# Graph block on one core: segment maxima by scans over turned scores, masks for six tiles at once, one-hot compares on VectorE, and keys spread by one product a tile

## The chip, the cores and the metric

One core of one Trainium2 chip runs the whole program. The metric is the device time of one execution in microseconds; lower is better. The kernel before took 2632.53 us in the median of three runs (2624.95 to 2636.48).

The engines in the text: TensorE (PE, matmuls, with PEld for its weight loads), VectorE (DVE), ScalarE (ACT), GpSimd (POOL), SyncE (SP, which issues most transfers). Each works through its own instructions in the order written and waits only on semaphores.

## The reference

The block has 6250 nodes with 256 features and 206,250 directed edges sorted by destination. Three parts are added up: attention over the graph's edges, a dense mixer layer, and a mixture of eight experts.

```python
xn = _layernorm(x, axis=-1)
x = x + _L0_gnn_ref(xn, src, dst, ...) + _L0_mix_ref(xn[None], ...)[0]
x = x + _L0_ffn_ref(_layernorm(x, axis=-1)[None], ...)[0]
# the graph part (every node also has an edge to itself)
q = jnp.tanh(x @ Wq + bq)                     # 25 columns
k = x @ Wk + bk
w = jnp.sum(q[s] * k[d], axis=1) / d_k
wmax = jax.ops.segment_max(w, d, num_segments=N)
ew = jnp.exp(w - wmax[d])
denom = jax.ops.segment_sum(ew, d, num_segments=N)
out = jax.ops.segment_sum((ew / denom[d])[:, None] * x[s], d, num_segments=N)
# the mixer: linear attention, norm, 256 -> 1024 -> 256 with relu, norm
# the experts: softmax router over 8, top 2, gelu MLPs 256 -> 256 -> 256, residual
```

The change touches only the graph part: how `wmax` is found, how it is used, and which engine makes the masks and one-hot matrices. The dense part's work stays as it is, but its instructions stand among the graph part's on the same engines.

## The kernel before, in words

The nodes are cut into 49 blocks of 128. The edges of one block fill at most 36 tiles of 128 edges (`CH`), in six groups of six (`NG`, `GT`). For each block:

- SP loads the tiles' source and destination numbers, and spreads the destinations over all 128 partitions as 16-bit integers (six transfers a block, `spread_dst`).
- POOL gathers one row of 284 floats per edge, 36 indirect transfers a block into one of two halves of `gathered_rows`. A half is free again when the aggregate products of the block two before have read it.
- ACT turns the spread destinations into transposed one-hot matrices in two passes, absolute difference and relu (`e0` to `e5`, L662 and L664).
- PE multiplies each one-hot tile with the block's keys, kept as three bf16 parts of 25 columns: three products a tile into one bank (`k0` to `k5`, L824). DVE multiplies with the gathered queries and sums (L1200, L1203): a score per edge.
- DVE keeps `far_mask`, 0 where an edge belongs to a node and minus 2^100 elsewhere (one instruction a tile, L1186, `t0` to `t5`), adds the scores and takes a running maximum (L1210, L1212), reduces it (`mx`, L1222), has PE turn it (`mt`, L830), and rounds the maximum into two bf16 parts, which PE spreads back to the edges with 36 small products (`me`, L835).
- ACT makes 128x128 weights, exp of mask plus bias, four tiles a stage (`w0` to `w8`, L676); PE adds up weights times gathered rows (`a0` to `a8`, L850); DVE merges in the edge to itself (`mg`, L1253).

The dense stages of a block are `q`, `qphi`, `att`, `attT`, `o`, `x1T` (mixer attention and its norm), `f1a`, `f1b`, `f2a`, `f2b` (the 1024-wide layer, then two norms on DVE: `norm_2_3`), `xmT` (PE turns the result, ACT copies it out of PSUM), `lg` and `rt` (router), `h0` to `h3` and `y0` to `y3` (experts, `s0` to `s3` their sums on DVE).

The order is written by hand: one string, `ORDER`, that every engine goes through, doing whichever stages it has a part in. One pass of it is called a step here. Step s works on the aggregate of block s, the dense part of block s-1, the scores of block s+1, and the last experts of block s-2. `AHEAD` and `FIRST` are the strings for the first two passes, among which the mixer's key-value sums of all blocks are worked off. Before the change many masks of L1186 fill the gaps between the short dependent instructions of the first norm and of the router (`link_rest`, `link_mask`).

## Time and profile before

| | |
|---|---|
| median of the runs | 2632.53 us |
| the profiled execution | 2632.1 us, its span 2630.3 us |
| granted TensorE clock, mean | 0.99 |
| PE busy | 2459.8 us (94%) |
| weight loads (PEld) busy | 2142.3 us (81%) |
| DVE busy | 2099.4 us (80%) |
| ACT busy | 1703.8 us (65%) |
| POOL busy | 1712.3 us (65%) |

PE is busy nearly throughout and could be taken for the only bound. But the chain of work that ended last runs over PE for 35% of the span, ACT for 26% and DVE for 23%: the engines hand work to each other, and each engine's fixed order decides whether the next piece of work is ready in time. POOL's busy time leaves out about 0.3 us between two gathers, which the profile puts down to issue.

### The profile page before, as it was taken

The numbers are of one execution on the slowest core, as the hardware profiler recorded it, in microseconds if no ns is written. First come the engines' busy times: TensorE is split into PE (matmuls) and PEld (weight loads), VectorE is DVE, ScalarE is ACT, GpSimd is POOL, SyncE is SP. The second block draws the span as 40 slices with busy tenths as digits, with TensorE's granted clock in tenths as the row PEclk, the third lists the DMA queues.
The fourth block names the chain that finished last, engine by engine and source line by source line (L and its number), as shares of the span: only waits on it lengthen the run. The fifth ranks groups of instructions, "written<-read, shape, count | busy, mean of one in ns | idle before, by whom it ended". The sixth has DMA issues, their size and how long they took to land.

```text
span 2630.3 us, 57829 instructions
## 1 busy us (share of the span) xinstructions
PE 2459.8 (94%) x19800; PEld 2142.3 (81%) x19801; DVE 2099.4 (80%) x8541; ACT 1703.8 (65%) x4394; POOL 1712.3 (65%) x1781
## 2 busy tenths in 40 slices
PE   6789999999999999999999999999999999999997
PEld 6455888888888888888888888888888888888886
DVE  6445888888888887888888888888887888888864
ACT  5354766766767666667667667676676676676753
POOL 1473677777776776777777767767766777777600
PEclk9989999999999999999999999999999999999998
DMA  8873455555455555555554554554554555555600
GB/s 259 266 257 110 138 141 151 152 143 167 140 142 162 142 146 152 141 148 159 143 163 140 142 162 139 142 161 141 145 159 137 145 161 143 156 146 141 162 12 5
DMA packets 213259, 391.92 MB, mean 149 GB/s; under 512 B 60569, under 2 KB 154913, under 8 KB 212449
## 3 DMA queue, kind: packets, MB, share of 16 engines
q0 software_dynamic: 84848, 257.04, 35.7%
q1 hardware_dynamic: 120144, 116.30, 14.2%
q10 hardware_dynamic: 7968, 14.83, 1.9%
q8 instruction: 159, 2.61, 0.4%
q14 instruction: 140, 1.14, 0.1%
HBM read 366.66 MB, written 21.35 MB: 148 GB/s over the span
## 4 chain that ended last, share of the span: by engine, by line
PE 35%; ACT 26%; DVE 23%; DMA 9%; SPq 4%; issue 3%; DVEq 0%; ACTq 0%
ACT weights L676 10%; DMA onehot_t<-dst_row 8%; PE bank_d L964 7%; PE bank_d L937 7%; PE bank_d L944 7%; ACT onehot_t L662 5%; ACT onehot_t L664 4%; PE bank_d L871 3%; DVE ln_small L1288 3%; DVE max_partial L1212 3%; PE bank_d L812 2%; ACT L720 2%; PE bank_agg L850 2%; ACT h_ff L720 2%; DVE ln_small L1289 2%
## 5 line engine op out<-in xcount | busy, mean ns | idle before, releaser
L572 POOL DMA_INDIRECT gathered_rows<-node_table,src_idx x1764 | 1704.5, 966 | 723.6 <-issue 551.0
L850 PE MATMUL bank_agg<-gathered_rows,weights 128*128 128x257 f32 x3528 | 808.5, 384 | 2.1 <-ACT weights L676 2.1
L850 PEld LDWEIGHTS bank_agg<-gathered_rows,weights 128*128 128x128 f32 x3528 | 670.9, 191 | 97.1 <-issue 2.4
L676 ACT ACTIVATE weights<-far_mask,exp_bias 128x128 f32<-128x128 bf16 x1764 | 544.4, 387 | 146.0 <-PE bank_agg L850 146.0
L1212 DVE SCALAR_TENSOR_TENSOR max_partial<-far_mask,scores,max_partial 128x128 f32<-128x128 bf16 x1470 | 409.7, 347 | 8.4
L964 PE MATMUL bank_d<-xn_t,w_expert 128*128 128x128 f32 x3136 | 384.1, 278 | 4.4 <-ACT h_ff L720 0.3
L1186 DVE TENSOR_SCALAR far_mask<-iota_b,dst_local 128x128 bf16<-128x128 bf16 x1764 | 381.8, 270 | 5.4 <-DVE dst_local L1173 0.2
L964 PEld LDWEIGHTS bank_d<-xn_t,w_expert 128*128 128x128 f32 x3136 | 363.0, 193 | 15.4 <-ACT h_ff L720 9.1
L662 ACT ACTIVATE onehot_t<-onehot_t,node_id 128x768 bf16<-128x768 int16 x294 | 272.8, 928 | 91.6 <-DMA onehot_t<-dst_row 91.6
L664 ACT ACTIVATE onehot_t<-onehot_t 128x768 bf16<-128x768 bf16 x294 | 247.9, 843 | 9.3
L824 PEld LDWEIGHTS bank_scores<-block_keys,onehot_t 128*128 128x128 bf16 x5292 | 173.4, 96 | 64.1 <-issue 54.7
L937 PE MATMUL bank_d<-xn_t,w_ff 128*128 128x128 f32 x1568 | 201.6, 282 | 25.3 <-ACT xn_t L691 25.3
L824 PE MATMUL bank_scores<-block_keys,onehot_t 128*128 128x25 bf16 x5292 | 177.6, 174 | 38.4 <-ACT onehot_t L664 38.1
L720 ACT ACTIVATE h_ff<-bank_d,col_vectors 128x128 f32<-128x128 f32 x588 | 162.4, 377 | 78.0 <-PE bank_d L964 77.4
L937 PEld LDWEIGHTS bank_d<-xn_t,w_ff 128*128 128x128 f32 x1568 | 184.3, 193 | 30.6 <-ACT xn_t L691 30.6
L871 PE MATMUL bank_d<-w_expert,h_ff 128*128 128x256 f32 x784 | 185.3, 379 | 0.0
L944 PE MATMUL bank_d<-w_ff,h_ff 128*128 128x256 f32 x784 | 181.1, 384 | 0.0
L691 ACT ACTIVATE xn_t<-bank_d 128x256 f32<-128x256 f32 x147 | 54.2, 369 | 166.0 <-PE bank_d L892 166.0
L944 PEld LDWEIGHTS bank_d<-w_ff,h_ff 128*128 128x128 f32 x784 | 145.0, 190 | 17.7
L871 PEld LDWEIGHTS bank_d<-w_expert,h_ff 128*128 128x128 f32 x784 | 141.5, 190 | 15.2
L706 ACT ACTIVATE h_ff<-bank_d,col_vectors 128x128 f32<-128x128 f32 x392 | 110.9, 365 | 33.1 <-PE bank_d L937 33.1
L1288 DVE TENSOR_SCALAR ln_small<-ln_small 128x1 f32<-128x1 f32 x441 | 120.1, 272 | 11.0
(200 smaller groups left out, 3085.7 us busy)
## 6 DMA issues: line engine op xcount, KB each, us to landing
onehot_t<-dst_row SPq DMA_DIRECT2D x294, 192.0 KB, 4.2
gathered_rows<-node_table,src_idx POOLq DMA_INDIRECT x1764, 2.9
own_rows<-node_table SPq DMA_DIRECT2D x49, 128.5 KB
block_x<-xn_turned SPq DMA_DIRECT2D x49, 128.0 KB
xn_t_loaded<-xn_turned SPq DMA_DIRECT2D x49, 128.0 KB
block_x<-in_xpad SPq DMA_DIRECT2D x49, 128.0 KB, 2.7
block_x<-node_table SPq DMA_DIRECT2D x49, 128.0 KB, 3.2
out<-result SPq DMA_DIRECT2D x49, 128.0 KB, 4.7
```

What stands on the lines that cost most here:

```text
L572: nc.gpsimd.indirect_dma_start(out=rows[:, par, j, :], out_offset=None, in_=table, in_offset=bass.IndirectOffsetOnAxis(ap=src_i[:, place, ...
L662: nc.scalar.activation(gap, group, ACT.Abs, bias=node_id[:, s:s + 1] if node is None else node).then_inc(G["gap"][0], 1)
L664: nc.scalar.activation(gap, gap, ACT.Relu, bias=1.0, scale=-1.0).then_inc(G["oh"][0], 1)
L676: ins = nc.scalar.activation(wgt[:, j % (RING * PT), :], farm[:, par, j, :], ACT.Exp, bias=ebias[:, par, j:j + 1])
L824: ins = pe.matmul(b_s[:, j * SM:(j + 1) * SM], onehot[:, g * GT + j, :], kcur[:, par, a * SM:(a + 1) * SM], start=(a == 0), stop=(a == 2))
L850: ins = pe.matmul(b_a[:, 0:AGG], wgt[:, j % (RING * PT), :], rows[:, par, j, 0:AGG], start=(j == 0), stop=(j == CH - 1))
L871: ins = pe.matmul(b_y[p][:, e * D:(e + 1) * D], hex_[p][:, e, m, :], s_e2[:, 2 * p + e, m, :], start=(m == 0), stop=(m == 1))
L937: ins = pe.matmul(b_d[1 + half][:, m % 4 * P:(m % 4 + 1) * P], s_w1[:, c, m * P:(m + 1) * P], xt[:, c, :], start=(c == 0), stop=(c == 1))
L944: ins = pe.matmul(b_d[0][:, 0:D], hff[:, m, :], s_w2[:, m, :], start=(m == 0), stop=(m == FC - 1))
L964: ins = pe.matmul(b_d[1 + p % 2][:, (2 * e + m) * P:(2 * e + m + 1) * P], s_e1[:, 2 * p + e, c, m * P:(m + 1) * P], xt[:, c, :], start=(c ...
L1186: return v.tensor_scalar(farm[:, par, j, :], iota_b[:, :], dloc[:, j:j + 1], -BIG, ALU.not_equal, ALU.mult)
L1212: ins = v.scalar_tensor_tensor(mx[:, k, :], farm[:, par, j, :], score[:, j:j + 1], mx[:, k, :], ALU.add, ALU.max)
```

## The change

- `keys`: the three products of 25 columns a tile become one of 78 columns (three key parts, and three parts of the node's score of the edge to itself). The results alternate between two banks. DVE's `group_scores` then multiplies 450 elements instead of 150 (L1200 and L1203 before), sums 450, and sums the three self-score columns.
- The one-hot matrices come from DVE (`compare`, six instructions a block, in place over the spread integers), in two buffers, and no longer from ACT. One transfer a block spreads the destinations instead of six, two steps ahead.
- `mask` makes six tiles in one instruction of 128x768; there is one mask buffer instead of two, and masks hold 1 and 0 (ACT's exp multiplies by minus 2^100).
- The maximum: PE turns the 128x36 scores into 36x128 (`g1`), DVE runs a forward and a backward scan with breaks at segment borders, PE turns the tile ends (`g2`), DVE scans over the tiles, PE turns the carries (`g3`), DVE repeats both scans with them, PE turns the result back (`g4`). `mx`, `mt` and `me` go.
- The weight of the edge to itself goes through the aggregate: a 258th column holds the difference of self score and maximum. After the last aggregate DVE divides it by the weight sum (`self_gap`), ACT takes its exp (`self_weight`, both in stage `mg`), and DVE merges (`mh`).
- `ORDER` is rewritten. The dense stages keep their order; the graph stages between them move.

```diff
-ORDER = """xt t0 q qphi w0 y2 w1 e0 s2 att y3 w2 s3 a0 attT nb t1 k0 e1 w3 a1 o w4 t2 a2 w5 e2 a3 w6 a4 c x1T w7 t3
...
+ORDER = """e0 q qphi w0 y2 e1 w1 s2 att e2 y3 w2 s3 br a0 attT e3 k0 w3 a1 o e4 k1 w4 a2 k2 e5 w5 a3 k3 w6 a4 k4 x1T w7 a5 k5
+           f1a g1 f1b w8 g2 f2a g3 f2b g4 a6 f0 a7 f1 a8 mg xmT f2 lg mh h0 rt f3 h1 h2 f4 y0 cT h3 f5 cb2 s0 y1 s1""".split()
...
             def keys(s, par, G, g):
                 pe.wait_ge(G["oh"][0], at(G["oh"], s, g + 1))
-                if g >= 1:
-
-                    pe.wait_ge(G["ku"][0], at(G["ku"], s, g))
+                if g >= 2:
+
+                    pe.wait_ge(G["ku"][0], at(G["ku"], s, g - 1))
                 for j in range(GT):
-
-                    for a in range(3):
-                        ins = pe.matmul(b_s[:, j * SM:(j + 1) * SM], onehot[:, g * GT + j, :],
-                                        kcur[:, par, a * SM:(a + 1) * SM], start=(a == 0), stop=(a == 2))
+                    ins = pe.matmul(b_s[g % 2][:, j * KEYS:(j + 1) * KEYS], onehot[:, par, g * GT + j, :], kcur[:, par, :],
+                                    start=True, stop=True)
                 ins.then_inc(G["ke"][0], 1)
...
+            def turn_scores(s):
+                pe.wait_ge(M["sc"][0], at(M["sc"], s))
+                pe.transpose(t_scores, score[:, :], identf[:, :]).then_inc(M["t1"][0], 1)
...
             def weight_parts(s, par, first):
-                return {f"w{q}": (lambda q=q: weights(s, par, M, q, first)) for q in range(NP)}
+                def self_weight():
+                    act.wait_ge(M["ts"][0], at(M["ts"], s))
+                    nc.scalar.activation(sm[:, par, 5:6], sm[:, par, 4:5], ACT.Exp).then_inc(M["es"][0], 1)
+
+                return {**{f"w{q}": (lambda q=q: weights(s, par, M, q, first)) for q in range(NP)}, "mg": self_weight}
...
+            def mask(g, G, replaced=None):
+                tiles = slice(g * GT, (g + 1) * GT)
...
+                v.tensor_tensor(farm[:, tiles, :], iota_b[:, :].unsqueeze(1).broadcast_to([P, GT, P]),
+                                dloc[:, tiles].unsqueeze(2).broadcast_to([P, GT, P]), ALU.not_equal).then_inc(G["far"][0], 1)
+
+            def compare(s, par, place, h, node, G, g):
+                dve.wait_ge(G["dst"][place], h * 16 + 16)
...
+                v.tensor_scalar(onehot[:, par, g * GT:(g + 1) * GT, :].rearrange("p a b -> p (a b)"),
+                                spread[par][:, g * GT * P:(g + 1) * GT * P], node, None, ALU.is_equal).then_inc(G["oh"][0], 1)
+
+            def group_scores(s, par, place, h, G, g, link):
...
+                if G is M:
+                    v.tensor_reduce(start[:, tiles], found[:, :, 3 * SM:KEYS], AX.X, ALU.add)
+                v.tensor_tensor(prod, found[:, :, 0:3 * SM].rearrange("p t (a k) -> p t a k", a=3),
+                                rows[:, par, tiles, CQ:CQ + SM].unsqueeze(2).broadcast_to([P, GT, 3, SM]),
+                                ALU.mult).then_inc(G["ku"][0], 1)
+                dve.wait_ge(G["ku"][0], at(G["ku"], s, g + 1))
+                ins = v.tensor_reduce(score[:, tiles], pflat[:, :].rearrange("p (t k) -> p t k", t=GT), AX.X, ALU.add)
...
+                def tile_scans():
+                    dve.wait_ge(M["t1"][0], at(M["t1"], s))
+                    link(v.tensor_tensor_scan(fwd[:, :], brk[:, 0:P], t_scores, -BIG, ALU.add, ALU.max))
+                    v.tensor_tensor_scan(bwd[:, ::-1], brk[:, 1:P + 1][:, ::-1], fwd[:, ::-1], -BIG, ALU.add,
+                                         ALU.max).then_inc(M["f0"][0], 1)
...
+                def bias():
+                    dve.wait_ge(M["t4"][0], at(M["t4"], s))
+                    link(v.tensor_tensor(start_max[:, :], start[:, :], t_max_e, ALU.max))
+                    v.tensor_tensor(rows[:, par, :, D + 1], start[:, :], start_max[:, :], ALU.subtract)
+                    v.tensor_tensor(ebias[:, par, :], score[:, :], start_max[:, :], ALU.subtract).then_inc(M["eb"][0], 1)
+                    dve.wait_ge(M["eb"][0], at(M["eb"], s))
...
+                def self_gap():
+                    _, _, link, close = chain_of(dve, M["gap"], s)
+                    dve.wait_ge(M["wu"][0], at(M["wu"], s))
+                    link(v.tensor_scalar(c(0), b_a[:, D:D + 1], 0.5, None, ALU.max))
+                    link(v.reciprocal(c(1), c(0)))
+                    close()
+                    v.tensor_tensor(c(4), b_a[:, D + 1:D + 2], c(1), ALU.mult).then_inc(M["ts"][0], 1)
```

PE's rows from the end of `f2b` to the router's logits, before: L944 is `f2b`, L850 the aggregate's groups of four tiles, L824 a group of keys, L892 `xmT`, L954 `lg`.

```order
L944 MATMUL bank_d<-w_ff,h_ff 128x256 x3
L850 MATMUL bank_agg<-gathered_rows,weights 128x257 [waits m_weights_ready]
L850 MATMUL bank_agg<-gathered_rows,weights 128x257 x3
...
L824 MATMUL bank_scores<-block_keys,onehot_t 128x25 [waits m_keys_used,m_onehot_ready]
L824 MATMUL bank_scores<-block_keys,onehot_t 128x25 x17
L892 MATMUL bank_d<-ident_f,block_rows 128x128 [waits d_xm_ready]
L892 MATMUL bank_d<-ident_f,block_rows 128x128
L954 MATMUL bank_d<-w_router,xn_t 128x8 [waits d_xm_t_ready]
```

Four such groups of L850 stand there before (`a5` to `a8`). In the changed kernel the same stretch of PE reads as follows; L988 is `f2b`, L878 `g4`, L894 the aggregate, L936 `xmT`, L998 `lg`.

```order
L988 MATMUL bank_d<-w_ff,h_ff 128x256 x3
L878 MATMUL bank_max<-ident_f,backward_max 128x36 [waits m_segment_max_ready]
L894 MATMUL bank_agg<-gathered_rows,weights 128x258 [waits m_weights_ready]
L894 MATMUL bank_agg<-gathered_rows,weights 128x258 x3
L894 MATMUL bank_agg<-gathered_rows,weights 128x258 [waits m_weights_ready]
L894 MATMUL bank_agg<-gathered_rows,weights 128x258 x3
L894 MATMUL bank_agg<-gathered_rows,weights 128x258 [waits m_weights_ready]
L894 MATMUL bank_agg<-gathered_rows,weights 128x258 x3
L936 MATMUL bank_d<-ident_f,block_rows 128x128 [waits d_xm_ready]
L936 MATMUL bank_d<-ident_f,block_rows 128x128
L998 MATMUL bank_d<-w_router,xn_t 128x8 [waits d_xm_t_ready]
```

One group of the aggregate and the group of keys have moved ahead of this stretch; one small turn has come in.

DVE in the same stretch of the changed kernel: L1467 is the last instruction of `norm_2_3` (its result is what `xmT` turns), L1294 to L1296 are `g4`, L1242 masks, L1313 to L1316 `self_gap`, L1473 the router's first instruction.

```order
L1467 TENSOR_SCALAR block_rows<-block_rows,ln_small 128x256 [waits d_dve_chain]
L1469 TENSOR_TENSOR block_rows<-block_rows 128x256 [waits d_xm_ready]
L1294 TENSOR_TENSOR start_and_max<-start_scores,bank_max 128x36 [waits m_segment_max_turned]
L1295 TENSOR_TENSOR gathered_rows<-start_scores,start_and_max 128x36 [waits m_dve_chain]
L1296 TENSOR_TENSOR exp_bias<-scores,start_and_max 128x36
L1242 TENSOR_TENSOR far_mask<-iota_b,dst_local 128x768 [waits m_weights_ready,m_exp_bias_ready]
L1242 TENSOR_TENSOR far_mask<-iota_b,dst_local 128x768 [waits m_weights_ready]
L1313 TENSOR_SCALAR softmax_cols<-bank_agg 128x1 [waits m_weights_used]
L1314 RECIPROCAL softmax_cols<-softmax_cols 128x1 [waits m_self_gap_chain]
L1316 TENSOR_TENSOR softmax_cols<-bank_agg,softmax_cols 128x1 [waits m_self_gap_chain]
L1242 TENSOR_TENSOR far_mask<-iota_b,dst_local 128x768 [waits m_weights_ready]
L1473 TENSOR_REDUCE router_small<-bank_d 128x1 [waits d_logits_ready]
```

And ACT there, changed kernel: L701 is `w8`, L708 the new `self_weight`, L717 the copy of `xmT`'s result, L738 the router's exp.

```order
L701 ACTIVATE weights<-far_mask,exp_bias 128x128 [waits m_weights_used]
L701 ACTIVATE weights<-far_mask,exp_bias 128x128 x3
L708 ACTIVATE softmax_cols<-softmax_cols 128x1 [waits m_self_gap_ready]
L717 ACTIVATE xn_t<-bank_d 128x256 [waits d_xm_transposed]
L738 ACTIVATE router,router_small<-bank_d,router_small 128x8 [waits d_logit_max_ready]
```

Before, the instruction ahead of the copy was a pass of one-hot work (L664), and the exp of the edge to itself (L669) stood at the start of the step, ahead of `w0`.

DVE after the first norm, changed kernel: L1453 is the norm's result, L1456 to L1459 its tail, L1249 a compare, L1258 to L1263 the scores of groups 1 and 2; `m_keys_used`, which PE's later key groups wait for, is raised by L1259.

```order
L1453 SCALAR_TENSOR_TENSOR block_rows<-block_rows,ln_small,row_vectors 128x256 [waits d_dve_chain]
L1456 TENSOR_TENSOR block_rows<-block_rows,row_vectors 128x256 [waits d_x1_ready]
L1457 RECIPROCAL inv_sum<-aggregate 128x1
L1458 SCALAR_TENSOR_TENSOR block_rows<-aggregate,inv_sum,block_x 128x256 [waits d_dve_chain]
L1459 TENSOR_TENSOR block_rows<-block_rows,row_vectors 128x256 [waits d_dve_chain]
L1249 TENSOR_SCALAR onehot_t<-onehot_t,node_id 128x768 [waits m_dst_spread0]
L1258 TENSOR_REDUCE start_scores<-bank_scores 128x6 [waits m_rows_gathered0_1,m_keys_spread]
L1259 TENSOR_TENSOR score_products<-bank_scores,gathered_rows 128x450
L1263 TENSOR_REDUCE scores<-score_products 128x6 [waits m_keys_used]
L1258 TENSOR_REDUCE start_scores<-bank_scores 128x6 [waits m_rows_gathered0_2,m_keys_spread,m_dve_chain]
```

Before, PE's second group of keys stood behind `x1T`, so the scores of group 1 were taken only after the norm's result had been turned; now the first five groups of keys stand on PE ahead of `x1T`.

## Rows read from the trace of the kernel before

**Rows 1.** Groups of instructions, whole span: busy us, mean ns, idle before and releaser.
```profile
L572 POOL DMA_INDIRECT gathered_rows<-node_table,src_idx x1764 | 1704.5, 966 | 723.6 <-issue 551.0
L662 ACT ACTIVATE onehot_t<-onehot_t,node_id 128x768 bf16<-128x768 int16 x294 | 272.8, 928 | 91.6 <-DMA onehot_t<-dst_row 91.6
```

**Rows 2.** Merges of the aggregate: durations min/median/max, first and last start.
```profile
L1253 DVE SCALAR_TENSOR_TENSOR aggregate<-own_rows,softmax_cols,bank_agg x48: 473/477/483, 295.4 to 2563.6; 128x257 f32<-128x257 f32 x48
```

**Rows 3.** Stretches: length, busy of PE PEld DVE ACT POOL, PE clock, DMA.
```profile
400.00:2400.00 2000.00, 1916.42 (x16127) 1699.91 (x16126) 1682.47 (x6937) 1357.03 (x3516) 1438.92 (x1489) 1.00 0.53 149
2580.00:2600.00 20.00, 13.81 (x66) 11.09 (x64) 7.74 (x27) 3.04 (x10) 0.00 (x0) 0.74 0.02 7
```

**Rows 4.** PE's waits, 400 to 2400 us: total, times, longest.
```profile
PE bank_scores L824 <- ACT onehot_t L664: 35.3, 39, 2.6
PE bank_d L937 <- ACT xn_t L691: 21.3, 41, 0.5
```

**Rows 5.** Timeline of PE in one step: start, length, instructions, idle before.
```profile
1130.13 1.04 PE L835 MATMUL bank_max<-shift_parts,onehot_t 128*128 128x2 bf16 x36
1131.03 1.14 PE L906 MATMUL bank_d<-xn_t_loaded,w_mix_q 128*128 128x128 f32 x8
...
1148.78 2.05 PE L937 MATMUL bank_d<-xn_t,w_ff 128*128 128x128 f32 x16 [0.53 <-ACT xn_t L691]
...
1156.98 7.10 PE L850 MATMUL bank_agg<-gathered_rows,weights 128*128 128x257 f32 x32
1163.91 0.60 PE L824 MATMUL bank_scores<-block_keys,onehot_t 128*128 128x25 bf16 x18
1164.37 0.42 PE L892 MATMUL bank_d<-ident_f,block_rows 128*128 128x128 f32 x2
1165.26 0.61 PE L954 MATMUL bank_d<-w_router,xn_t 128*128 128x8 f32 x4 [0.47 <-ACT xn_t L691]
```

**Rows 6.** Timeline of DVE in the same step.
```profile
1137.57 2.36 DVE L1186 TENSOR_SCALAR far_mask<-iota_b,dst_local 128x128 bf16<-128x128 bf16 x12
...
1146.90 0.42 DVE L1362 TENSOR_TENSOR block_rows<-block_rows,row_vectors 128x256 f32<-128x256 f32 x1
1148.30 0.31 DVE L1200 TENSOR_TENSOR score_products<-bank_scores,gathered_rows 128x150 f32<-128x150 f32 x1
...
1157.18 0.42 DVE L1369 TENSOR_TENSOR block_rows<-bank_d,block_rows 128x256 f32<-128x256 f32 x1 [1.19 <-PE bank_d L944]
1160.47 0.49 DVE L1371 SCALAR_TENSOR_TENSOR block_rows<-block_rows,ln_small 128x256 f32<-128x256 f32 x1
1164.04 0.42 DVE L1375 TENSOR_TENSOR block_rows<-block_rows 128x256 f32<-128x256 f32 x1
```

**Rows 7.** DVE groups, shapes apart, whole span: busy us, mean ns.
```profile
L1186 DVE TENSOR_SCALAR far_mask<-iota_b,dst_local 128x128 bf16<-128x128 bf16 x1764 | 381.8, 270 | 5.4 <-DVE dst_local L1173 0.2
L1200 DVE TENSOR_TENSOR score_products<-bank_scores,gathered_rows 128x150 f32<-128x150 f32 x294 | 91.4, 311 | 45.4 <-PE bank_scores L824 42.1 <-issue 2.7
L1222 DVE TENSOR_REDUCE max_rows<-max_partial 128x128 f32<-128x768 f32 x49 | 72.8, 1486 | 1.7
```

**Rows 8.** Timeline of PE: long gaps and the products behind them.
```profile
1041.93 0.64 PE L824 MATMUL bank_scores<-block_keys,onehot_t 128*128 128x25 bf16 x18 [2.55 <-ACT onehot_t L664]
1042.41 3.35 PE L850 MATMUL bank_agg<-gathered_rows,weights 128*128 128x257 f32 x8
1476.00 0.60 PE L824 MATMUL bank_scores<-block_keys,onehot_t 128*128 128x25 bf16 x18 [2.48 <-ACT onehot_t L664]
1476.45 1.98 PE L850 MATMUL bank_agg<-gathered_rows,weights 128*128 128x257 f32 x8
2564.70 5.60 PE L964 MATMUL bank_d<-xn_t,w_expert 128*128 128x128 f32 x48
2606.75 0.69 PE L892 MATMUL bank_d<-ident_f,block_rows 128*128 128x128 f32 x2 [6.88 <-DVE block_rows L1373]
2608.78 7.10 PE L964 MATMUL bank_d<-xn_t,w_expert 128*128 128x128 f32 x48
```

536 lines of the change are left out of this document (274 added, 262 removed).

## The prediction

> **What bounds the kernel now.** I read the page's shares first, then the period of the steps, then a step's timeline on each engine. The merge of the aggregate comes once a step: from 295.4 to 2563.6 us in 47 steps, so 48.26 us a step [rows 2]. PE is busy for 1916.4 of 2000 us in the steady stretch [rows 3], which is 46.2 us a step and leaves 2.0 us of idle time. Of that, 0.85 us a step is a wait for the one-hot matrices from ACT (35.3 us over some 41 steps), 0.5 us a wait for the first norm's copy [rows 4], and 0.47 us a wait for the copy of `xmT`'s result [rows 5]. POOL needs 966 + about 310 ns per gather (551.0 us of issue over 1764) [rows 1], 36 times: 45.9 us a step. So two floors lie just under the period. PE's idle time is short only because its graph work lies where the dense part makes it wait: after `f2b` DVE takes from 1157.18 to 1164.04 for two norms [rows 6], and PE fills that with four groups of the aggregate and one of keys, 1156.98 to 1164.37 [rows 5]. What the change is worth depends on whether such fillings remain.
>
> **What it saves.** A group of keys takes PE 0.46 us (1163.91 to 1164.37 [rows 5]), 18 pairs of load and product of 25.5 ns. Six products of 78 columns are unknown: between six such pairs, 0.15 us, and 78 columns at the 0.92 ns a column of the 128-column fp32 products (1148.78 to about 1150.66 for 16), 0.43 us. I take 0.25: 1.3 us a step saved (0.2 to 1.9). `me` goes with 0.9 us (1130.13 to 1131.03 [rows 5]), `mt` with 0.2; the six small turns of `g1` to `g4` cost 0.4 together at the 0.11 us of a 128-column turn (L892, two in about 0.22). Net 2.0 us of PE's work. The 258th column is nothing. ACT loses two passes a group, 928 ns for the first [rows 1], some 10 us a step; its wait for the spread destinations and PE's 0.85 us wait for it go too. That gives time only where ACT is waited for.
>
> **What DVE gets.** Its rate on plain fp32 operands is (420 - 311)/(256 - 150), about 1.05 ns an element [rows 6, 7], with about 0.15 us fixed. The score product of 450 elements then takes 0.63 us, its sum 0.62, the new small sum 0.2: 1.5 us a group with the gaps, against 0.7 before. For a compare (two-byte in and out, one scalar) the nearest row is L1186, 270 ns alone and at most 0.2 us in a run of 12 for 128 elements [rows 6, 7]; less the fixed part that is some 0.25 ns an element, so 0.35 us; the upper end is the fp32 rate, 0.95. For a mask (two tensor operands of 768 elements) the ends are the same, 0.35 and 0.95 us. I take 0.9, since every operation with two tensors in the trace runs at the slow rate. The Trainium skill speaks to this: "Vector Engine (DVE) Microarchitecture Reference", section 5.1, gives two-byte operands of a two-source operation two elements a cycle, but found one element read again and again as such a source to run at one, which is how `dst_local` is read here. By its faster rule a mask would be near 0.5 us and the step 0.8 us shorter than my sum. The scans have no row: 0.3 us at the fp32 rate, 0.5 at the slowest rate of the trace (L1222, 768 elements in 1486 ns [rows 7]). Each pair stands under at least 1.8 us of PE's dense products (`f1b`, `f2b`), so either end costs nothing. In sum DVE loses about as much as it gains (36 masks, 36 maxima and L1222 go, some 19 us; the new work is about 20 us) and is no bound as a total. Its places are.
>
> **Where the order makes PE wait.** Four places, each a difference of two sums.
>
> A. `f2b` to `xmT`. DVE's result comes at 1164.04 - 1156.98 = 7.06 us after PE's last product of `f2b` [rows 5, 6]. PE now has three groups of the aggregate, 3 x 1.73 (6.93 us for four [rows 5]) = 5.2, and one turn, 0.1. It waits 1.75 us.
>
> B. `xmT` to `lg`. Before, PE's logits start 0.89 us after its turn (1164.37 to 1165.26), 0.47 of it idle [rows 5]. Now ACT's copy is queued behind `self_weight`, which waits for DVE's `self_gap`, and that stands behind L1469 (0.35), `g4` (0.65, three of 0.2 with gaps), two masks (1.8) and its own three (0.5): 3.3 us after the norm's result. With ACT's exp 0.25, the copy 0.3 and passing 0.1 the logits start at 3.95; after the turn's 0.2 PE idles 3.7 us. With fast masks it is 2.7. Everything of the router and the experts hangs behind it, and nothing of the aggregate is left to fill it.
>
> C. `k3` on PE waits until DVE has used group 1's scores. DVE takes those only after the whole first norm: 3.29 us (1157.18 to 1160.47 for the same chain [rows 6]), 0.5 for L1453, 1.4 for the tail (1146.90 to 1148.30 [rows 6]), a compare 0.35, sum and product 0.85, passing 0.2 to start: 6.6 us after `o`. PE has `k1`, `a2`, `k2`, `a3`: 4.0 us. It waits 2.6 us (2.5 to 3.2 by the price of the compare).
>
> D. `g1`. From group 1's product DVE has 0.65 + 1.5 + 0.35 + 3 x 1.5 = 7.0 us to the last scores, PE 2 x 1.73 + 0.2 + 1.9 + 0.75 for three small groups of keys: 6.3. It waits 0.7.
>
> Elsewhere (`y2` behind the experts' sums, 0.3) it stays near what it was. The wait before `f1a` is now covered by `a5` and `k5`. So the step is 48.26 - 2.0 (work) - 0.85 - 0.5 - 0.45 (idle replaced) + 1.75 + 3.7 + 2.6 + 0.7 = 53.2 us.
>
> **The clock.** A long gap costs twice. In the tail, after PE had idled 6.88 us before `xmT`, the granted clock is at its lower level of 1.2 GHz for a while (0.74 as the mean of 2580 to 2600 us, where similar gaps stand [rows 3]): 48 expert products take 7.10 us instead of 5.60, and the turn takes 0.69 instead of 0.42 [rows 5, 8]; with the logits it is 2.1 us. After 2.55 us of idle time eight products of the aggregate took 3.35 us, after 2.48 us 1.98 [rows 8]. Between A's wait and B's, 5.5 us, PE does 0.2 us of work, so I add 2.1 us there. C's 2.6 us lies where the rows show both; a fall there would cost 1.4 and be swallowed half by D. I add nothing. The step becomes 55.3 us. What the Trainium skill says in "TensorE: Matmul & The Clock Gate" (longer idle gaps between bursts bring the halved rate back) agrees with the rows.
>
> **The sum.** Steps 1 to 47 have all four places; in step 0 and the last nothing or little of it applies. 47 x (55.3 - 48.3) = 329 us. Before the steady stretch ACT is freed of 12 groups of one-hot work and PE of some key products, but two compares more on the integer list and some short DVE instructions come in: -5 us. From the profiled execution's 2632 us (its own time 2632.1 us, span 2630.3; the median is 2632.5, the same) that gives 2956 us; I say 2955.
>
> **The rivals.**
> 1. The same waits, but the clock holds: 47 x (53.2 - 48.3) = 230, so 2857 us. For it: 1476.00, a gap of 2.48 us without a fall [rows 8]. Against: the gap here is twice as long. 0.25, with fast masks (2820 us) included.
> 2. The clock falls at C too, or stays low longer than in the tail, and compares cost 0.95 us: 2 to 3 us more a step, 3050 to 3100 us. 0.13.
> 3. The engine loads decide, not the places: PE's work falls to 44.2 us a step, and POOL's 45.9 us becomes the period. That is faster: 2632 - 47 x 2.4 = 2520 us. It takes over once A, B and C together stay under about 1.7 us. For it: PE's 94%. Against: A alone is 1.75 and follows from rows alone, and B cannot be under 2 us at the cheapest masks. 0.05.
> 4. POOL's gathers slow down beside DVE's longer operations. They have some 9 us of slack a step at 55 us, so this changes nothing.
>
> **How the numbers follow.** Forecast 0.55, rivals as given, 0.02 for something near no change (gains of 5 us on one side of the waits and none of the gaps). What a measurement can tell from no change is about 0.5%, 13 us. The range goes from rival 1 with fast masks, a little below, to the lower part of rival 2: 2800 to 3070 us. Faster 0.05, same 0.02, slower 0.93.
>
> **What would show it.** Merges about 55 us apart. On PE: a wait of 1.7 us before L936 on DVE L1467, of about 3.7 before L998 on ACT L717, of 2.6 before L848 on DVE L1259, and of under 1 before L864. On ACT: L708 waiting for L1316, and L717 right behind it. L1242 near 0.9 us, L1249 near 0.35, L1259 near 0.63. Expert products at half rate behind L998, and a granted clock well under 0.99. POOL waits for PE once a step. It is wrong if L998 follows L936 within 2 us, or if PE's busy share stays over 90%.

## The result and the profile after

The changed kernel takes 2999.03 us in the median of four runs (2993.37 to 3002.43), the kernel before 2634.29 us in the median of four beside them: a ratio of 1.139, 95% interval 1.1357 to 1.1424. It is slower, and inside the range. The profiled execution took 2993.37 us with a span of 2991.4 us. One execution of the first run below took 4170.20 us, in a slow state with a granted clock of 0.581 that no other execution here was in; the median given there counts it, the ratio does not.

The page after, where it answers to the table of before (busy us, share of the span, instructions; granted TensorE clock by slice), and its group of gathers (busy us, mean ns, idle before and releaser; [rows 1]):

```profile
PE 2548.3 (85%) x14755; PEld 2163.0 (72%) x14756; DVE 2047.0 (68%) x6252; ACT 1239.9 (41%) x3806; POOL 1740.8 (58%) x1782
PEclk6799999999999999999999999999999999999998
L606 POOL DMA_INDIRECT gathered_rows<-node_table,src_idx x1764 | 1732.4, 982 | 1029.0 <-issue 547.1
```

Every engine's share fell. PE has fewer instructions and is still busy 88 us longer than before (2459.8), because the mean granted clock fell from 0.99 to 0.917. In the steady stretch [rows 3] PE is busy for 1733.6 of 2000 us instead of 1916.4, at a clock of 0.93 instead of 1.00:

```profile
400.00:2400.00 2000.00, 1733.60 (x10300) 1495.17 (x10301) 1419.94 (x4337) 837.10 (x2616) 1268.05 (x1291) 0.93 0.47 129
1237.00:1241.00 4.00, 4.00 (x23) 3.08 (x20) 3.32 (x9) 0.00 (x0) 3.09 (x4) 0.57 0.50 125
```

The period, from one instruction that comes once in each of the 49 steps (minimum/median/maximum duration, first and last start; the same instruction started at 278.4 and 2589.7 before):

```profile
L1457 DVE RECIPROCAL inv_sum<-aggregate x49: 152/155/158, 285.9 to 2950.1; 128x1 f32<-128x1 f32 x49
```

Over 48 steps that is 55.50 us a step against 48.15 by the same count before. 48 times 7.35 us is 353 us; the other 8 us of the 361 lie before the first of them. All periods below are counted in this way.

PE's waits from 400 to 2700 us (total, times, longest), and below them what the other engines wait for; [rows 4] is the answer to compare:

```profile
PE bank_d L998 <- ACT xn_t L717: 135.0, 41, 3.4
PE bank_scores L848 <- DVE score_products L1259: 105.1, 42, 2.5
PE bank_d L936 <- DVE block_rows L1467: 52.8, 41, 1.3
PE bank_agg L915 <- DVE block_rows L1405: 15.0, 41, 0.4
...
POOL gathered_rows L606 <- PE bank_agg L894: 400.2, 41, 11.1
```

These are B (3.3 us a step), C (2.5), A (1.3), and the wait before `y2` (0.4). POOL, which before had an almost full step, waits some 10 us a step for its buffers. PE's timeline in one step (start, length, instructions, idle before) shows what stands behind two of the waits:

```profile
1202.39 0.44 PE L936 MATMUL bank_d<-ident_f,block_rows 128*128 128x128 f32 x2 [1.28 <-DVE block_rows L1467]
1206.13 0.78 PE L998 MATMUL bank_d<-w_router,xn_t 128*128 128x8 f32 x4 [3.30 <-ACT xn_t L717]
1206.76 7.07 PE L1008 MATMUL bank_d<-xn_t,w_expert 128*128 128x128 f32 x48
...
1236.81 0.37 PE L848 MATMUL bank_scores<-block_keys,onehot_t 128*128 128x78 bf16 x6 [2.50 <-DVE score_products L1259]
1237.02 3.66 PE L894 MATMUL bank_agg<-gathered_rows,weights 128*128 128x258 f32 x8
...
1244.80 0.27 PE L864 MATMUL bank_max<-ident_f,scores 128*36 128x128 f32 x1
```

The 48 expert products took 5.60 us at the higher clock level [rows 8] and take 7.07 here; the eight products of the aggregate behind C took 1.98 and take 3.66, at a granted clock of 0.57 (the window 1237 to 1241 above), which lies at the lower of the two levels, 1.2 GHz. Over the 47 steps that have both gaps in full, the 48 products take 7.69 us in the mean and never 5.60; the eight take 2.83, between 1.98 in 15 steps and 3.67. The outcomes come in turn: from the step at 457 us on, the eight take 1.98, about 2.85 and 3.66 us in one step after the other, and the 48 have a cycle of three as well, though the gaps ahead of them are the same in every step to 0.02 us. `g1` (L864) waits for nothing.

DVE and ACT at B, from both timelines, show the queue that the prediction described:

```profile
1202.37 0.44 DVE L1469 TENSOR_TENSOR block_rows<-block_rows 128x256 f32<-128x256 f32 x1
...
1203.28 1.83 DVE L1242 TENSOR_TENSOR far_mask<-iota_b,dst_local 128x768 bf16<-128x768 bf16 x2
...
1205.41 0.16 DVE L1316 TENSOR_TENSOR softmax_cols<-bank_agg,softmax_cols 128x1 f32<-128x1 f32 x1
...
1205.60 0.20 ACT L708 ACTIVATE softmax_cols<-softmax_cols 128x1 f32<-128x1 f32 x1 [11.88 <-DVE softmax_cols L1316]
1205.71 0.37 ACT L717 ACTIVATE xn_t<-bank_d 128x256 f32<-128x256 f32 x1
```

PE had turned the block by 1202.8. ACT's copy of it (L717) starts at 1205.71, right behind the small exp of the self edge (L708), which waited for DVE's last of three small instructions (L1316) behind two masks of six tiles.

### The profile page after: what moved, and what is told of

It is laid out like the page before. It is cut to its first block, busy times and chain, and to the rows that moved or that the text cites. A ratio compares the mean times of both kernels' runs of the same rounds, so it can differ in the third digit from the quotient of the medians.

```text
span 2991.4 us, 44565 instructions
## 1 busy us (share of the span) xinstructions
PE 2548.3 (85%) x14755; PEld 2163.0 (72%) x14756; DVE 2047.0 (68%) x6252; ACT 1239.9 (41%) x3806; POOL 1740.8 (58%) x1782
## 4 chain that ended last, share of the span: by engine, by line
PE 66%; DVE 27%; issue 3%; DMA 2%; ACT 1%; SPq 0%; DVEq 0%; ACTq 0%
PE bank_d L1008 15%; PE bank_agg L894 14%; PE bank_agg L915 6%; PE bank_d L988 6%; PE bank_d L981 6%; PE bank_d L915 6%; DVE ln_small L1395 4%; DVE far_mask L1242 3%; PE bank_d L838 3%; DVE ln_small L1396 2%; DVE ln_small L1384 2%; PE bank_scores L848 2%; DVE block_rows L1405 2%; PE bank_d L998 2%; PE bank_d L970 1%
## 5 line engine op out<-in xcount | busy, mean ns | idle before, releaser
L894 PE MATMUL bank_agg<-gathered_rows,weights 128*128 128x258 f32 x3528 | 891.9, 403 | 2.9 <-ACT weights L701 2.9
L894 PEld LDWEIGHTS bank_agg<-gathered_rows,weights 128*128 128x128 f32 x3528 | 677.2, 199 | 99.7 <-ACT weights L701 3.7
L701 ACT ACTIVATE weights<-far_mask,exp_bias 128x128 f32<-128x128 bf16 x1764 | 550.9, 391 | 135.7 <-PE bank_agg L894 135.7
L1008 PE MATMUL bank_d<-xn_t,w_expert 128*128 128x128 f32 x3136 | 471.0, 322 | 0.0
L1008 PEld LDWEIGHTS bank_d<-xn_t,w_expert 128*128 128x128 f32 x3136 | 460.7, 237 | 6.3
L1242 DVE TENSOR_TENSOR far_mask<-iota_b,dst_local 128x768 bf16<-128x768 bf16 x294 | 269.9, 956 | 3.5
L708 ACT ACTIVATE softmax_cols<-softmax_cols 128x1 f32<-128x1 f32 x49 | 9.9, 203 | 568.2 <-DVE softmax_cols L1316 568.2
L848 PEld LDWEIGHTS bank_scores<-block_keys,onehot_t 128*128 128x128 bf16 x1764 | 101.1, 101 | 184.4 <-DVE onehot_t L1249 135.2
L848 PE MATMUL bank_scores<-block_keys,onehot_t 128*128 128x78 bf16 x1764 | 114.8, 203 | 125.0 <-DVE score_products L1259 117.5
L717 ACT ACTIVATE xn_t<-bank_d 128x256 f32<-128x256 f32 x147 | 55.6, 378 | 340.5 <-PE bank_d L936 340.5
L988 PE MATMUL bank_d<-w_ff,h_ff 128*128 128x256 f32 x784 | 194.7, 391 | 0.0
L1263 DVE TENSOR_REDUCE scores<-score_products 128x6 f32<-128x450 f32 x294 | 182.8, 622 | 10.0
L1259 DVE TENSOR_TENSOR score_products<-bank_scores,gathered_rows 128x450 f32<-128x450 f32 x294 | 181.0, 616 | 0.0
L998 PE MATMUL bank_d<-w_router,xn_t 128*128 128x8 f32 x196 | 45.6, 343 | 156.2 <-ACT xn_t L717 156.2
L998 PEld LDWEIGHTS bank_d<-w_router,xn_t 128*128 128x128 f32 x196 | 41.0, 291 | 168.0 <-ACT xn_t L717 168.0
```

The costliest lines, as they stand in the source:

```text
L701: ins = nc.scalar.activation(wgt[:, j % (RING * PT), :], farm[:, j, :], ACT.Exp, bias=ebias[:, par, j:j + 1], scale=-BIG)
L848: ins = pe.matmul(b_s[g % 2][:, j * KEYS:(j + 1) * KEYS], onehot[:, par, g * GT + j, :], kcur[:, par, :], start=True, stop=True)
L894: ins = pe.matmul(b_a[:, 0:n], wgt[:, j % (RING * PT), :], rows[:, par, j, 0:n], start=(j == 0), stop=(j == CH - 1))
L988: ins = pe.matmul(b_d[0][:, 0:D], hff[:, m, :], s_w2[:, m, :], start=(m == 0), stop=(m == FC - 1))
L1008: ins = pe.matmul(b_d[1 + p % 2][:, (2 * e + m) * P:(2 * e + m + 1) * P], s_e1[:, 2 * p + e, c, m * P:(m + 1) * P], xt[:, c, :], start=(c ...
L1242: v.tensor_tensor(farm[:, tiles, :], iota_b[:, :].unsqueeze(1).broadcast_to([P, GT, P]), dloc[:, tiles].unsqueeze(2).broadcast_to([P, GT, ...
```

## Experiments: what the long waits cost

**Filling B's gap with products that nothing needs.** This separates idle time from the clock that follows it, since the wait stays.

```diff
 def p_logits():
+    for _ in range(7):
+        pe.matmul(b_e[:, 0:D], s_w2[:, 0, 0:P], s_w2[:, 0, :], start=True, stop=True)
```

> Edit: seven fp32 products more (128x256, from weights that are there anyway, into a bank that is free then) on TensorE right behind the turn of xmT's result, ahead of the wait for ScalarE's copy. They are worth 3.0 us at 0.43 us each and fill the 3.3 us in which TensorE idles there. The outputs stay the same. Theory: the wait costs twice, once as idle time and once as a lower granted clock behind it (the 48 expert products of L1008 take 7.07 us there against 5.60 in the kernel before). With the gap filled the logits start when they did, the wait before L998 falls from 3.3 to under 0.6 us, L1008 x48 goes back to about 5.6 us and the first logits from 0.78 to about 0.55 us: about 1.9 us a step less, 47 x 1.9 = 90 us, so about 2910 us. Rival: the clock there doesn't hang on the gap (it is the load of the step as a whole, or it falls in the gap before k3 and stays down): then the products stay at 7.07 us and the time stays at 2999 us, or grows by the 0.2 to 0.5 us a step by which the filling overshoots.

Measured: 2887.52 us, ratio 1.098 (1.0958 to 1.1002), 111 us faster with more work. PE's timeline:

```profile
1220.84 0.44 PE L936 MATMUL bank_d<-ident_f,block_rows 128*128 128x128 f32 x2 [1.32 <-DVE block_rows L1469]
1221.11 3.19 PE L997 MATMUL bank_extra<-w_ff 128*128 128x256 f32 x14
1224.59 0.61 PE L1000 MATMUL bank_d<-w_router,xn_t 128*128 128x8 f32 x4 [0.29 <-ACT xn_t L717]
1225.06 5.60 PE L1010 MATMUL bank_d<-xn_t,w_expert 128*128 128x128 f32 x48
```

The logits still start 3.75 us after the turn, and the 48 products are at 5.60 us in all 47 steps seen. The period fell from 55.50 to 53.17 us. The clock behind B costs 2.3 us a step, and it hangs on the gap.

**Filling C's gap too**, with five more products ahead of the keys of group 3:

> Edit: the kernel after with both long gaps filled by products that nothing needs: seven ahead of the logits as in the first run, and five (2.15 us) ahead of the keys of group 3. All of the kernel's own work and order stay, and so do its outputs. Theory: this is the kernel after with all of its waits and none of the clock's falls. The run with one gap filled kept a granted clock of 0.974 and still had the fall behind k3 in some steps; with both filled the clock stays at 0.99, eight products behind k3 take 1.98 us in every step, and the time is 2999 less the clock's whole share: 10 to 45 us under the 2887.5 of the run with one gap filled, so 2840 to 2880 us. That is where the first rival of the prediction stood (2857 us), and the step is then near the 53.2 us that was summed without the clock. Rival: the fall behind k3 has nothing to do with its gap: the same 2887 us, or up to 10 us more.

Measured: 2840.08 us, ratio 1.0777 (1.0759 to 1.0795), 52.22 us a step. The granted clock of the steady stretch is 1.00 and the eight products behind C take 1.98 us in all 45 steps seen, as the theory said:

```profile
1235.05 0.37 PE L851 MATMUL bank_scores<-block_keys,onehot_t 128*128 128x78 bf16 x6 [0.35 <-DVE score_products L1264]
1235.26 1.98 PE L897 MATMUL bank_agg<-gathered_rows,weights 128*128 128x258 f32 x8
```

So the clock costs 55.50 - 52.22 = 3.3 us a step, 159 us of the whole: 2.3 behind B and 1.0 behind C. The rest of the loss, 2840 - 2634 = 206 us, is waits less work saved.

**self_weight behind the copy on ACT**, by its stage name alone:

```diff
-return {**{f"w{q}": (lambda q=q: weights(s, par, M, q, first)) for q in range(NP)}, "mg": self_weight}
+return {**{f"w{q}": (lambda q=q: weights(s, par, M, q, first)) for q in range(NP)}, "mh": self_weight}
```

> Edit: ScalarE's exp of the edge to itself (self_weight) moves from the stage mg to mh, that is behind its copy of xmT's result and behind the logits' part, nothing else. Theory: the wait before L998 is ScalarE's queue; the copy then comes right behind the turn and the wait falls from 3.3 to about 0.5 us. But the router's part on VectorE stands behind the same masks, so TensorE waits again before the routed products (h2): some 2 us of the wait come back there. The period falls by 0.5 to 2.5 us (with or without the clock's fall), so 2880 to 2975 us. Rival: the queue on ScalarE is the whole of it and nothing else is late: the wait goes with 2.8 us and the clock's fall with it, 4.9 us a step, about 2770 us.

Measured: 2864.6 us, ratio 1.0906 (1.0888 to 1.0924). PE's waits:

```profile
PE bank_scores L848 <- DVE score_products L1259: 110.3, 44, 2.5
PE bank_d L1008 <- ACT h_ff L746: 68.8, 43, 2.0
PE bank_d L936 <- DVE block_rows L1467: 56.0, 43, 1.4
PE bank_d L998 <- ACT xn_t L717: 20.4, 43, 0.5
```

The wait before L998 is 0.47 us, as before the change, and 1.6 us a step come back before `h2` (L1008), which waits for ACT's gelu. ACT's queue explains that one too: in the timeline its router step (L738) waits 3.28 us for DVE's L1473, and the gelu stands behind it. DVE comes to L1473 only behind the masks. So the place in ACT's queue is the cause of B's wait as it stood, and the masks keep 1.6 us of it alive elsewhere. The period fell by 2.5 us, to 53.01: 1.2 of waits, and 1.3 that is left for the clock. In the step looked at, 32 products ahead of the new gap take 3.82 us and 16 behind it 2.05, and some of what follows is slower again. The median came out 15 us below the range given; the profiled execution, at 2879.04 us, is the slowest of the five.

**The three masks behind the router**, self_weight left where it is (`g4 a6 a7 a8 mg xmT lg mh h0 rt f0 f1 f2 f3`):

> Edit: the order alone; the three masks f0, f1 and f2 stand behind the router (rt) and no longer between g4 and lg. self_weight stays ahead of the copy. Theory: VectorE's two masks of 0.96 us are what holds self_gap; without them the wait before L998 falls from 3.3 to about 1.5 us, and the router is no longer behind f2: 1.8 us a step less if the clock still falls, about 4 if it holds: 2810 to 2915 us. Rival: the masks only move the wait: the maxima's VectorE work at h2 or the aggregate's end stands behind them instead, and the time stays within 30 us of 2999.

Measured: 2869.99 us, ratio 1.0924 (1.0905 to 1.0942). B's wait is 1.55 us and nothing new appears among PE's waits. The 48 products take 5.60 us in 16 of 47 steps and mostly 7.23 in the others.

```profile
PE bank_d L998 <- ACT xn_t L717: 66.8, 43, 1.7
```

Both halves of B's cause are thereby seen, each alone: without the masks 1.55 us are left, without the queue place 0.47 and the part that comes back.

**Both at once** (`xmT mg lg mh`, masks behind `rt`):

> Edit: the order alone: xmT and its copy ahead of mg, the masks f0 to f3 behind the router. Theory: with nothing ahead of the copy on ScalarE and nothing of the masks ahead of the router on VectorE, the wait before L998 falls to about 0.5 us as in the run that moved self_weight alone, and the 1.90 us that came back there before the routed products (h2) goes too. The clock holds. 5 us a step less than the 55.8 of the kernel after: 50.8, 47 x 5 = 235, about 2765 us. Rival: the wait before h2 is not the masks but the router's own chain of short VectorE instructions; then it stays at 1.9 us and the time stays at about 2865 us.

Measured: 2781.94 us, ratio 1.0568 (1.0546 to 1.059), 50.95 us a step. The wait before L998 is 0.47 us, and there is none before `h2`. The clock did not hold everywhere: the first eight steps show 5.60 us for the 48 products, and then 38 in a row show 7.23, all of them behind the same gaps of 1.3 us (A) and 0.5 us, while the products behind C's 2.5 us were at full speed in most.

**Group 1's scores ahead of the first norm**, against C:

```diff
-w3 a1 o e4 k1 w4 a2 k2 e5
+w3 a1 e4 k1 o w4 a2 k2 ot e5
```

Here `ot` is the last part of `norm_1`, from the addition of L1456 on, and the rest of the order stays.

> Edit: the order alone, and the last two instructions of the first norm as a stage of their own: the scores of group 1 (k1) stand ahead of the first norm on VectorE and the norm's tail behind those of group 2. Theory: k3 waits on TensorE (2.5 us before L848) because VectorE takes group 1's scores only behind the whole first norm, and the clock falls behind that wait (eight products L894 take 3.66 us instead of 1.98). Then the wait goes with 2.5 us, the clock's 1.6 us with it, and some 0.7 us come back before x1T: 3.4 us a step less, about 2840 us. Rival 1: the clock doesn't hang on this gap: only 1.8 us a step less, about 2915 us. Rival 2: x1T becomes late by as much as k3 was: no change, 2990 to 3010 us.

Measured: 2944.06 us, ratio 1.1207 (1.1188 to 1.1225): 55 us instead of the 160 expected, and less than the first rival gave. C's wait fell from 2.50 to 0.46 us (now before `k5`), 1.1 us came back before `g1`, and the timeline shows where the clock's part went:

```profile
1220.08 0.37 PE L848 MATMUL bank_scores<-block_keys,onehot_t 128*128 128x78 bf16 x6 [0.46 <-DVE score_products L1259]
...
1223.44 0.29 PE L864 MATMUL bank_max<-ident_f,scores 128*36 128x128 f32 x1 [1.14 <-DVE scores L1263]
...
1240.30 1.02 PE L998 MATMUL bank_d<-w_router,xn_t 128*128 128x8 f32 x4 [3.29 <-ACT xn_t L717]
1241.17 8.33 PE L1008 MATMUL bank_d<-xn_t,w_expert 128*128 128x128 f32 x48
```

The 48 products behind B now take 8.30 us in the mean instead of 7.69, and the logits 1.02 instead of 0.78. What the clock costs behind one gap depends on more than that gap: on what stands elsewhere in the step, or on the step's length, which changes with it. No run tells the two apart. The expectation added the clock's cost up gap by gap, and that was its fault.

**Both of B and C**, and then `a5` behind `f2b` for A as well:

> Edit: the order of the run before (xmT ahead of mg, masks behind the router) and group 1's scores ahead of the first norm. Theory: what a wait costs on the clock hangs on the other waits of the step: moving the scores alone brought 55 us where 2.5 us of wait and 1.6 us of clock were at stake in each step, because the expert products behind the copy then took 8.33 us instead of 7.07. With the waits behind xmT gone as well, moving the scores brings its 0.9 us of idle time (2.5 less the 0.46 and 1.14 that came back) and no more clock than is still lost: 48 to 50 us a step, 2640 to 2730 us. Rival: the gains add as if each stood alone (5 and 4.1 us a step): 46.7 us a step, about 2570 us.

> Edit: as the run before, and four tiles of the aggregate (a5) behind f2b instead of before f1a, which gives TensorE the fourth group while VectorE takes the two norms, as in the kernel before. Theory: the 1.3 us wait before L936 goes; 0.5 to 0.9 us of it come back before f1a, where a5 covered the first norm's copy. 0.4 to 0.8 us a step less than the run before, 20 to 40 us. If TensorE then no longer waits anywhere for over 1 us, the gathers of GpSimd (36 a step, 45.9 us) end the step, and the time doesn't fall under 2540 us. Rival: before f1a as much comes back as goes: the same time as the run before.

Measured: 2699.48 us (1.0257, 1.0232 to 1.0282) and 2686.82 us (1.0198, 1.0176 to 1.0219). The first holds: with B closed, moving the scores brings 82 us instead of 55, and the 48 products, at 8.30 us there, are at 5.60 in 24 of 47 steps and at 7.23 in the others, nearly always by turns. The second brought 13 us instead of 20 to 40: A's wait went, but the keys of group 5 wait 2.3 us for DVE, and the 16 products of `f1a` behind them take more than 2.03 us in 19 of 47 steps, up to 3.63 (2.02 in the run before it). A block of the aggregate covers one gap only, and it was covering this one.

## Experiments: a version that beats both

**The maximum's stages later** (`k5` behind `f1a`, `g1` ahead of `f2b` and `g2` behind it, `g3` behind the router, `g4` behind `h2`, all from the last order above):

> Edit: the order alone, from the last of the runs that moved stages (2687 us): the last group of keys (k5) goes behind f1a, and the maximum's stages later: g1 ahead of f2b, g2 behind it, g3 behind the router, g4 behind h2. Theory: in that run TensorE waits 2.34 us for VectorE's scores of group 3 before k5 and 0.71 us before g1, with products at the lower clock behind the first. Both waits go, and some 0.8 us come back before f1a for the first norm's copy: 2.2 us a step less, and 0.3 to 1 us of the clock: 2540 to 2590 us, which is less than the kernel before takes. GpSimd's 36 gathers of a block (45.9 us a step) then leave at most 1 us. Rival 1: the wait moves on: VectorE has as much to do between the first norm and f1b wherever the stages stand, and the maxima now hold up the router: 2640 us or more. Rival 2: GpSimd's gathers decide first, at more than 46 us a step beside the 8 waits of their buffers: 2600 us or more.

Measured: 2640.12 us, ratio 1.0038 (1.002 to 1.0055), 48.11 us a step. The time fits both rivals. The second is the one that the gathers bear out: 36 of 1.037 us and 0.30 us between two are 48.1 us, the step itself. PE's longest wait, 2.0 us a step before `g1`, is for DVE's scores, and DVE waits for gathered rows. The two waits, and the timelines of POOL and DVE:

```profile
PE bank_max L864 <- DVE scores L1263: 84.1, 43, 5.4
DVE start_scores L1258 <- DMA gathered_rows<-node_table,src_idx: 111.1, 43, 6.0
```
```profile
1227.52 2.72 POOL L606 DMA_INDIRECT gathered_rows<-node_table,src_idx  x1 [0.30 <-issue]
1230.54 1.12 POOL L606 DMA_INDIRECT gathered_rows<-node_table,src_idx  x1 [0.30 <-issue]
1231.97 1.43 POOL L606 DMA_INDIRECT gathered_rows<-node_table,src_idx  x1 [0.30 <-issue]
1233.70 0.95 POOL L606 DMA_INDIRECT gathered_rows<-node_table,src_idx  x1 [0.30 <-issue]
```
```profile
1226.75 2.66 DVE L1242 TENSOR_TENSOR far_mask<-iota_b,dst_local 128x768 bf16<-128x768 bf16 x3
...
1229.89 2.69 DVE L1242 TENSOR_TENSOR far_mask<-iota_b,dst_local 128x768 bf16<-128x768 bf16 x3
```

A gather takes 0.95 us. Of the 146 that start inside a mask, 94 take over 1.3 us, up to 3.45; one that started inside a scan 0.3 us ahead of a run of masks took 3.77. The first one shown ends at 1230.24, 0.83 us after its run of masks ended at 1229.41; the third at 1233.40, 0.82 us after 1232.58. DVE now waits 2.6 us a step for gathered rows. To separate the masks from the transfers beside them, one order (the one above with `f0` moved up between `g1` and `f2b`) was run with both forms of the mask:

```diff
-dloc = sb("dst_local", [P, CH], BF16)
+dloc = sb("dst_local", [P, CH])
...
-v.tensor_tensor(farm[:, tiles, :], iota_b[:, :].unsqueeze(1).broadcast_to([P, GT, P]),
-                dloc[:, tiles].unsqueeze(2).broadcast_to([P, GT, P]), ALU.not_equal).then_inc(G["far"][0], 1)
+for j in range(g * GT, (g + 1) * GT):
+    ins = v.tensor_scalar(farm[:, j, :], iota_b[:, :], dloc[:, j:j + 1], None, ALU.not_equal)
+ins.then_inc(G["far"][0], 1)
```

The single form takes each tile's numbers as a scalar, in four bytes; the wide form reads them as a second tensor.

> Edit: the order of the last run with one mask group (f0) moved up between g1 and f2b, and each mask of 768 columns made again by six operations of one tile each (one tensor and one scalar, 128x128), as the kernel before made them. Theory: in the last run the period is set by GpSimd, whose gathers take 0.95 us alone but up to 3.8 us when they start inside a run of the wide masks (one took 2.72 us over three masks from 1226.75 to 1229.41), 2.6 us a step in all. With short single operations the gathers pass between them as they do in the kernel before (mean 966 ns): the mean of a gather goes from 1045 to about 970 ns, GpSimd's step from 48 to 46 us, and the wait of VectorE for the gathered rows (2.6 us a step) goes. VectorE pays 1.9 us more for the masks (36 of 0.2 against six of 0.89). 46 to 47.5 us a step, 2545 to 2610 us, below the kernel before. Rival 1: the slow gathers come from the transfers that the order puts beside them, not from the masks: 2630 to 2650 us, and the mean of a gather stays at 1045 ns. Rival 2: VectorE's 1.9 us fall on the path before TensorE's combine turn (y1) or xmT: gathers fast, time 2620 to 2700 us.

> Edit: the same order as the run beside it, with the wide masks (128x768, two tensors). It differs from that run in the masks' form alone, and from the run of 2640 us in the place of f0 alone. Theory: gathers stay slow beside the masks, since these hold something that GpSimd needs while it makes its transfers; the time stays at 2620 to 2645 us, and every gather above 1.3 us starts inside a mask. Rival: if transfers were the cause, both runs have the same gathers and differ by VectorE's 1.9 us a step at most, this one the faster.

Measured: with single masks 2537.34 us, ratio 0.9635 (0.9612 to 0.9658), 45.92 us a step; with wide masks 2584.80 us, ratio 0.9815 (0.9793 to 0.9838), 46.90 us a step. The gathers of the three runs, wide masks in the order of 2640 us, single masks, wide masks in the same order as those:

```profile
L606 POOL DMA_INDIRECT gathered_rows<-node_table,src_idx x1764 | 1828.8, 1037 | 604.9 <-issue 541.3
```
```profile
L606 POOL DMA_INDIRECT gathered_rows<-node_table,src_idx x1764 | 1714.9, 972 | 610.8 <-issue 561.7
```
```profile
L606 POOL DMA_INDIRECT gathered_rows<-node_table,src_idx x1764 | 1769.7, 1003 | 606.3 <-issue 536.4
```

The masks' form decides, not the transfers: 31 ns a gather times 36 are 1.1 us a step, and the periods differ by 0.98. That holds although DVE's own part got dearer. The form changes more than one thing at once: the length of an operation, and whether it has a second tensor. The traces speak against the width alone: in the run of 2640 us 138 gathers start inside a compare, which has the same 768 columns and one tensor, and none took over 1.11 us. But a compare lasts only 0.42 us, so this is not a full separation. The version with single masks has all the rest of the change, in another order, and is 93.6 us faster than the kernel before, 8 us below the range given: PE is busy for 94% of the span and the granted clock is 0.991. The wide-mask run came out 35 us under the range given; moving one mask away from the others took 34 ns off the mean gather, the longest falling from 3.77 to 1.94 us, which I had not counted. Of its 104 gathers above 1.3 us, 97 start inside a mask; the other seven start inside a scan just ahead of one.

**The same form in the kernel after, in its own order:**

> Edit: the kernel after with its own order, and only the form of the masks changed: six operations of 128x128 with one tensor and one scalar for each of 128x768 with two tensors. Theory: the form that decided between the two runs before (2537 against 2585 us) decides nothing here, since GpSimd waits 11 us a step for its buffers in this order whatever its gathers take; what changes is VectorE's time, about 1.03 us against 0.9 for six tiles. The two masks ahead of self_gap then hold ScalarE's copy 0.3 us longer: the wait before L998 grows from 3.3 to about 3.6 us, and the time by 5 to 30 us, 3000 to 3030 us. The mean of a gather falls from 982 to about 970 ns all the same. Rival: the slow gathers were part of the loss: 2940 to 2990 us.

Measured: 3020.86 us, ratio 1.1483 (1.1455 to 1.1511), 22 us slower than after. The mean gather is 951 ns, and B's wait is 3.5 us a step:

```profile
PE bank_d L998 <- ACT xn_t L717: 144.8, 41, 3.6
```

What is worth 47 us in the tight order costs 22 in the loose one.

## Why the prediction came out as it did

Predicted 2955 us (2800 to 3070), measured 2999: the direction, the cause and three of the four places hold, and the total is 44 us short. In steps the sum was 55.3 us and 55.5 were measured, but some terms missed and made up for each other.

- **B**, 3.7 us: 3.3 measured, made up as described. L1469 0.36, `g4` 0.55 (0.65 taken), two masks 1.75 (1.8), the own three to ACT's start 0.57 (0.5), the exp only 0.11 start to start (0.25 taken). The runs that took out the queue place and the masks each alone confirm it.
- **C**, 2.6 us: 2.5, and the run with the scores ahead took it away.
- **A**, 1.75 us: 1.3. PE's filling is longer than the 5.2 + 0.1 counted, 5.49 for the three groups and 0.18 for the turn, and DVE's two norms take 6.94 us to L936 (1195.45 to 1202.39) instead of 7.06.
- **D**, 0.7 us: nothing. The term was mis-sized, and not merely hidden by the slow clock: with both gaps filled and the clock held, DVE has the last scores 6.5 us after the keys of group 3, and PE reaches `g1` after the same 6.5. Four groups of scores at 1.40 us, not 1.5, and a compare at 0.33 make most of the 0.5 us.
- **Waits and work together**: the sum without the clock was 53.2 us, and the run without falls has 52.2. The waits were counted 1.65 us too high (A, B, C, D). The saving of PE's work was then too high: without its waits the step there is 52.2 - 1.3 - 3.3 - 2.5 = 45.1 us, where the prediction had 48.26 - 2.0 - 0.85 - 0.5 - 0.45 = 44.5. 0.37 of this is the wait before `y2` (15.0 us over 41 steps), which it mentioned as 0.3 and left out of the sum. The rest, about 0.3 us, I cannot place.
- **The clock**, 2.1 us behind B and nothing at C: this is the step that failed. It is 3.3 us a step, 2.3 behind B and 1.0 behind C. The prediction had both outcomes for a gap of 2.5 us in its rows [rows 8], wrote that a fall "would cost 1.4 and be swallowed half by D", and added nothing. The eight products behind C were slowed in 32 of 47 steps, by 0.85 us in the mean over all, and there was no wait at D to swallow it. The trace of before has only three gaps of that size, too few to say how often the clock falls; but behind the third, which the prediction did not show, it fell too, so behind two of the three. Half of 1.4 was the better entry, and with D at its true size the sum would have been the same 55.3 for better reasons. That the total came near is in part luck: the clock's term was 1.2 us too low, and the four waits 1.65 us too high. The third gap of before:

```profile
2011.11 0.63 PE L824 MATMUL bank_scores<-block_keys,onehot_t 128*128 128x25 bf16 x18 [2.49 <-ACT onehot_t L664]
2011.59 3.46 PE L850 MATMUL bank_agg<-gathered_rows,weights 128*128 128x257 f32 x8
```

- **The prices**: masks 956 ns (0.9 taken), compares 416 ns alone and 0.33 in a row (0.35), score product 616 ns (0.63), its sum 622 (0.62), scans 411 to 476 ns (0.3 to 0.5), keys 0.21 us a group (0.25). The rows:

```profile
L1242 DVE TENSOR_TENSOR far_mask<-iota_b,dst_local 128x768 bf16<-128x768 bf16 x294 | 269.9, 956 | 3.5
L1249 DVE TENSOR_SCALAR onehot_t<-onehot_t,node_id 128x768 bf16<-128x768 int16 x294 | 122.0, 416 | 11.1 <-DMA onehot_t<-dst_row 6.0
```

 For the mask the slower of the two rules in the Trainium skill ("Vector Engine (DVE) Microarchitecture Reference", section 5.1) agrees with the trace: 956 ns, where the faster one would give about 0.5 us by the prediction's estimate.
- **The start**, -5 us: +7.5 by the first start of `inv_sum` (285.9 against 278.4 us). I had let PE's and ACT's relief outweigh the new short DVE work. Why wasn't tested. The prediction added 324 us to the span and 361 came: 13 of the 37 us between are the start, 7 are one step more with all the waits (48, not 47), and 16 the growth of a step by 7.35 us instead of 7.0.
- **The rivals**: the first (the clock holds) would have been 2857 us, and the run that holds it is 2840. The second (the fall at C too) is partly what happened. The third, 2520 us with POOL as the bound once the waits go, is what the best version nearly reached: 2537 us, with PE busy for 94% of the span and the gathers at 36 of 0.97 + 0.31 us, 46 us a step, beside it. The fourth (gathers slower beside DVE's longer operations, which changes nothing) was right on both counts here, and wrong beyond: in a tight order the same slowing costs 47 us.

## What to carry to other kernels

Before a small instruction is put into an in-order queue ahead of a copy on the critical path, trace what it waits for on the other engine: here 0.2 us of work, waiting for an engine that had two masks to do first, made a wait of 0.5 us into one of 3.3, with 2.3 us of slower clock behind it. Moving it alone gave 2.5 us a step back, moving the masks too 4.6. Filling a gap with useless products is a cheap experiment that prices the clock apart from the wait, and clock losses of several gaps must not be added up one by one. When moved stages stop paying, look at what was slack before: the wide masks cost nothing until the gathers beside them became the period.
